# An earlier table load in the last layer's two norms, and five steps of zero products fewer at the end, in a fused recurrent block on eight cores

## The edit

The choice of the table set looks one step ahead for the two squares of the last layer: the set of the following `ln_var` is loaded in front of the square, where it was loaded behind it. The number of loads stays. And the last five of the seven `warm` steps at the end of TensorE's list, 15 products of zeros, are gone, with their places in the list of PSUM banks.

```diff
@@ PE_ORDERS, last layer
-            down:3_a warm:22 centre2_a warm:23 var2_a warm:27 warm:17 warm:20 warm:16 warm:21 warm:26 warm:32
+            down:3_a warm:22 centre2_a warm:23 var2_a warm:27 warm:17
@@ BANK_STEPS: warm:21, warm:16, warm:26, warm:32 and warm:20 are taken out of their banks
@@ block.scalar
             table = None
             for place, (kind, layer, h, b) in enumerate(order):
-                if (table is None or kind not in SERVES[table]) and any(kind in k for k in SERVES.values()):
+
+                user = order[place + 1][0] if layer == LAST and kind in ("square1", "square2") else kind
+                if (table is None or user not in SERVES[table]) and any(user in k for k in SERVES.values()):
                     table = max(SERVES, key=lambda name: served(name, place))
                     sc.preload_act_table_set(table)
```

More of the change, by code:

```diff
@@ L332, in recurrent_attention_gated_by_experts @@
             """warm:2 first_average:0 k:3_a v:0_a v:3_a v:6_a k:0_b k:6_b q:2_b out:0_b up:1_a var2_a var1_b up:2_b
-            warm:18 warm:26 warm:29 warm:32""",
-            """warm:9 first_centre:2 q:4_a v:1_b q:1_b out:0_a var1_a pair_up:1 turn_weights warm:20 warm:22 warm:24
+            warm:18 warm:29 """,
+            """warm:9 first_centre:2 q:4_a v:1_b q:1_b out:0_a var1_a pair_up:1 turn_weights warm:22 warm:24
             warm:25 warm:27 experts_out:0""",
```

## The computation

```python
xn = layernorm(x)                                   # x is 2 x 1024 x 128
for i in range(8):                                  # the recurrent block, layer by layer
    Q  = elu(x @ Wq[i] + bq[i]) + 1                 # 16 heads x 64, seen as 8 blocks of 128
    K  = elu(x @ Wk[i] + bk[i]) + 1
    V  = x @ Wv[i] + bv[i]
    KV, sumK = sum_s(K * V), sum_s(K)
    att = Q * KV / (Q * sumK + 1e-6)
    x = layer_norm(gelu(att @ Wo[i] + bo[i]) + x) * ln1_s[i] + ln1_b[i]
    h = gelu(gelu(x @ W1[i] + b1[i]) @ W2[i] + b2[i])
    x = layer_norm(h + x) * ln2_s[i] + ln2_b[i]
s = x
g = silu(experts(xn))                               # 32 experts, top 4, one shared expert
out = x_in + s * g
```

## The kernel as it stood

| what | value |
|---|---|
| time, median of 3 runs | 583.88 us (583.59 to 584.15) |
| the profiled execution's own time | 583.99 us |
| its span on the slowest core, and the spans of all eight | 582.2 us; 579.5 to 582.2 us |
| granted TensorE clock, by core | 0.997 to 1.000 |
| busy share: TensorE, VectorE, ScalarE, GpSimd | 97%, 85%, 81%, 19% |
| table loads of ScalarE (L711) | 49, 62.9 us, 1283 ns each |
| first norm of the last layer: `gelu_y`, `sum1`, `square1` start at | 565.17, 565.68, 566.96 us |
| second norm: `gelu_down`, `sum2`, `square2` start at | 574.22, 574.73, 576.01 us |
| idle time of ScalarE just before `square2`, and what ended it | 1.31 us, the product of `centre2` |
| last scaling, last addition, issue of the store of the output | 578.57, 579.03, 579.49 us |

### Its profile

One profiled execution on the slowest core, in us unless ns is written; L12 is line 12 of the kernel. 1 busy time (PEld: TensorE's weight loads), 2 busy tenths in 40 slices (PEclk: granted clock), 3 DMA queues, 4 the chain that ended last, 5 costly groups with the idle time before them and its releaser, 6 DMA issues. The chain is left out here.

```text
span 582.2 us, 7418 instructions; the slowest of 8 cores (579.5 to 582.2 us)
## 1 busy us (share of the span) xinstructions
PE 562.4 (97%) x2024; PEld 370.6 (64%) x2024; DVE 495.5 (85%) x1228; ACT 474.5 (81%) x750; POOL 109.0 (19%) x116
## 2 busy tenths in 40 slices
PE   8999999999999999999999999999999999999999
PEld 6776547755467545775457755477554686458877
DVE  3999869996999958999599995999959999768961
ACT  5589777997869978799787997879978699787675
POOL 1101250003500035000350003500134200240010
PEclk9999999999999999999999999999999999999999
DMA  8630121000015000600006000050000500030000
GB/s 220 168 115 0 56 82 45 1 1 0 0 42 170 2 0 10 198 1 1 1 12 193 4 2 0 15 194 1 1 0 18 162 29 1 10 133 17 2 0 9
DMA packets 15608, 27.90 MB, mean 48 GB/s; under 512 B 2192, under 2 KB 4944, under 8 KB 15312
## 3 DMA queue, kind: packets, MB, share of 16 engines
q1 hardware_dynamic: 14704, 26.39, 14.7%
q10 hardware_dynamic: 864, 1.06, 0.6%
HBM read 27.27 MB, written 0.16 MB: 47 GB/s over the span
## 5 line engine op out<-in xcount | busy, mean ns | idle before, releaser
L719 ACT ACTIVATE phi_k<-bank,bias_k_exp 128x512 int32<-128x512 f32 x128 | 87.3, 689 | 36.5 <-PE bank L549 34.4
L588 PE MATMUL bank<-query,wo_scaled 128*128 128x512 f32 (+1 forms) x240 | 104.1, 581 | 0.0
L919 DVE SCALAR_TENSOR_TENSOR phi_k<-bank,bias_k,phi_k 128x512 f32<-128x512 f32 x128 | 93.2, 745 | 2.7 <-ACT phi_k L719 2.5
L928 DVE CUSTOM_DVE_ANT_0 phi_k<-phi_k,bank 128x512 f32<-128x512 f32 x128 | 86.4, 680 | 0.6 <-PE bank L549 0.3
L937 DVE SCALAR_TENSOR_TENSOR query<-bank,bias_q,query 128x512 f32<-128x512 f32 (+1 forms) x120 | 86.4, 727 | 0.5
L728 ACT ACTIVATE query<-bank,table_f 128x512 f32<-128x512 f32 (+1 forms) x120 | 79.6, 685 | 7.8 <-PE bank L549 7.2
L733 ACT ACTIVATE query<-query,slope 128x512 f32<-128x512 f32 (+1 forms) x120 | 82.7, 725 | 2.4 <-DVE slope L947 1.4
L588 PEld LDWEIGHTS bank<-query,wo_scaled 128*128 128x128 f32 x240 | 44.6, 190 | 46.4 <-issue 39.7
L737 ACT ACTIVATE query<-query 128x512 f32<-128x512 f32 (+1 forms) x120 | 71.4, 635 | 0.1
L711 ACT ACT_TABLE_LOAD x49 | 62.9, 1283 | 0.9
L850 POOL TENSOR_TENSOR wo_scaled_sum<-wo_scaled 128x512 f32<-128x512 f32 x8 | 11.1, 1386 | 256.9 <-DVE wo_scaled L971 256.9
(11 more groups left out here) (165 smaller groups left out, 1009.5 us busy)
## 6 DMA issues: line engine op xcount, KB each, us to landing
raw_k<-in_wqkv SPq DMA_DIRECT2D x16, 256.0 KB, 9.3
raw_v<-in_wqkv SPq DMA_DIRECT2D x16, 256.0 KB, 9.6
wo<-in_wo SPq DMA_DIRECT2D x16, 256.0 KB, 9.0
raw_q<-in_wqkv SPq DMA_DIRECT2D x14, 256.0 KB, 9.5
w<-in_w SPq DMA_DIRECT2D x1, 2176.0 KB, 13.1
up<-in_ff SPq DMA_DIRECT2D x8, 256.0 KB, 9.0
ff<-in_ff SPq DMA_DIRECT2D x8, 256.0 KB, 9.0
spread<-expert_weights SPq DMA_DIRECT2D x16, 128.0 KB
```

The costliest lines, as they stand in the source:

```text
L588: pe.matmul(bank_of(kind, 0, h)[:, 0:n], wg[:, b, :], query[u % RING_Q][:, 0:n], start=(b == 0), stop=(b == CB - 1)).then_inc(out_done[h], 1)
L719: sc.activation(phi_k[u % RING_K][:, :].bitcast(I32), bank_of("k", b, h)[:, :], ACT.Exp, scale=1.0 / K_STEPS, bias=bias_ke[:, layer, b:b + ...
L919: v.scalar_tensor_tensor(out=place[:, :], in0=bank_of("k", b, h)[:, :], scalar=bias_k1[:, layer, b:b + 1], in1=place[:, :].bitcast(I32), o ...
L928: v.tensor_tensor_reduce(place[:, :], place[:, :], bank_of("v", b, h)[:, :], 1.0, 0.0, ALU.mult, ALU.add, part_kv[:, h, b:b + 1]).then_inc ...
```

## Measured

Run time stayed within half a per cent, down by 0.24%.

The changed kernel takes 582.78 us (median of 18 runs), the kernel before 584.33 us in the runs beside it. The ratio is 0.9976, with a 95% interval of 0.9969 to 0.9984: 1.40 us faster (584.33 x 0.0024), between 0.93 and 1.81. The medians are of all runs, while the ratio, and the means over cores further down, leave out those in which a die ran at a lower clock, so that the ratio is not quite the quotient of the two medians. The forecast was 582.3 us, between 581.7 and 583.1.

What follows compares the result with a forecast made beforehand. The last 17 us were taken as one chain through the three engines, with TensorE's products of zeros outlasting the output's landing. Terms 0.35 + 0.45 + 0.8 = 1.6 us gave 583.88 - 1.6 = 582.3 us, range 581.7 to 583.1.

Steps and rivals of the forecast that it cites:

- The load fits ahead of the square: Last layer's norms: ScalarE idles 1.31 us before the square, the load takes 1.28, so the square stays where it is.
- The first norm: Last layer's first norm: 0.5 us freed on the chain, 0.35 us counted, because TensorE works through nine products of zeros.
- The second norm: Last layer's second norm: nothing stands in TensorE's way after the averaging product, so 0.45 us arrive at the output store.
- The end: Kernel's end: with 15 products of zeros gone, the landing of the output sets the end, 0.8 us more gained.
- the earlier chain is worth nothing while the five steps are there: Last layer to kernel end: the earlier chain gains nothing unless the five steps go; with them gone both terms show.

## Afterwards

### Why the prediction was right, and which of its steps were off

The forecast was 1.6 us faster; measured is 1.40 us faster (0.93 to 1.81), and 1.62 us less within each core of the profiled executions, from the last layer's `gelu_y` to the end of the span.

- **The main cause** is two things that need each other. ScalarE's table load of 1.28 us no longer stands between the square and the logarithm in either norm of the last layer (1.69 to 1.18 us from square to logarithm in the first, 1.70 to 1.24 in the second), and TensorE's products of zeros no longer outlast the landing of the output (2.76 to 2.12 us from the issue of the store to the end). With the loads moved alone the time from `gelu_y` of the last layer to the end of the span fell by 0.53 us, with the five steps gone alone by 0.60, with both by 1.62: the 0.46 us of the second norm appear only when TensorE doesn't hold the end.
- **The load fits ahead of the square.** It was forecast from 1.31 us of idle time against a load of 1.28, and it held: the square starts 1.78 us after `gelu_y`, as before (1.79). The Trainium skill, "ScalarE: Activation LUTs", section "What ACT_TABLE_LOAD costs", gives a load about 1283 ns and every switch a drain of about 1380 ns on top. The trace agrees on the load (1283 ns each); the drain isn't seen here: in the kernel before, the load began 0.01 us behind the square's end (567.35 and 567.36), and the logarithm 0.01 us behind the load's end (568.64 and 568.65).
- **The first norm was put too low.** Of 0.5 us freed, 0.35 was counted, because TensorE had been idle only 0.32 us before the feed-forward part's first product and nine products of zeros stand ahead of it. All of it arrives, 0.52 us (9.05 to 8.53 from `gelu_y` to `gelu_down`). With three of the nine products taken out of the changed kernel that stretch stayed at 8.53 us. The step that failed took the end of a row of products as the moment when TensorE is free: in the changed kernel that row ends at 571.47 by the trace, and the next product begins already at 571.31. It begins 0.50 us after VectorE's last operation begins, where it was 0.45 before, and the GELU behind it starts no later (1.16 us after VectorE's operation in all three kernels). So the idle time of 0.32 us was not all the room there was, and the delay that was left, 0.05 us, did not reach the GELU; why it didn't is not shown. The Trainium skill, "Perfetto Trace Analysis", section "Tensor Engine Instruction (MATMUL, LD_WEIGHTS)", says that the profiler estimates the end of such an instruction, from its size and a delay of the SBUF. The overlap of 0.16 us (571.31 to 571.47) fits that; no run here measures the real end.
- **The second norm was right**: 0.45 us forecast, 0.46 measured (5.26 to 4.80 from `gelu_down` to the store).
- **The end was put too high.** The whole closing wait of 0.8 us for TensorE was counted. A wait of 0.2 us stays in its place on every core, when TensorE has long been done, and 0.64 us were gained. That remainder was there before as well: the span ended 0.2 to 0.3 us after TensorE's last product on every core of the kernel before. TensorE did set the end: 15 further products of zeros lengthened the time within a core by 3.42 us and the device time by 4.50 (3.33 to 5.72).
- **One sentence was wrong**: that the earlier chain is worth nothing while the five steps are there. With the loads alone the time within a core still fell by 0.53 us, because the products of zeros stand behind the second norm's averaging product and start earlier by what the first norm gains. It had no part in the sum.
- The errors of 0.17 us down and 0.16 us up cancelled, and that the sum came out within 0.02 us of the traces' 1.62 is luck. The device times can't resolve either part alone: -0.12 us (-0.64 to +0.41) for the loads and -0.23 us (-0.82 to +0.35) for the steps. The mean span of all cores over all executions does: -0.49 us (-0.69 to -0.29) for the loads and -0.39 (-0.70 to -0.06) for the steps. That both are real rests on this and on the traces, where the eight cores of each kernel agree to 0.02 us up to the store, and where the time behind it lies apart: 2.71 to 2.81 us on the cores of the kernel before, 2.06 to 2.34 with the steps gone alone.

### What to carry to other kernels

A table load belongs in the idle time ahead of the last operation that runs under either set, not directly ahead of the one that needs it; compare the load with that idle time, and credit only what the next producer leaves (here 0.5 of 1.28 us, since the averaging product took the rest). Filler work at the end of an engine's list is free only until the output has landed: find which of the two waits closes the span, and expect that shortening one alone moves the end only as far as the other. For a change of half a microsecond in 580, durations within a core between two fixed operations show what the time of the slowest core can't, and the mean span of all cores over all executions can confirm it.

### What the runs showed of the hardware beyond the forecast

- A row of TensorE's products can overlap in the trace with the next one, by 0.16 us (571.47 against 571.31). The idle time that the trace gives between two such rows is then smaller than the room there is: 0.32 us was shown, a chain earlier by 0.5 us delayed the next product by only 0.02 to 0.05 us over the cores, and the GELU behind it not at all.
- The closing wait that is put down to TensorE never fell below 0.2 us, even with its last product done 0.45 us before the store was issued (579.34 and 579.79). What the 0.2 us are is not shown.
- The eight cores of one execution reach the same step of the last layer up to 3.6 us apart (562.89 to 566.46), with the same program. Their mean granted clocks of 0.997 and 1.000 hide a part of the reason: on four cores of the changed kernel the granted clock fell to 0.50, the lower level of 1.2 GHz, for some 3 us around 163, on core 7 from 163.5 to 166.5 us. TensorE of core 7 had been busy for 0.68 of the 3 us ahead of 162, and then without a gap. These cores took 75.2 to 75.5 us from `gelu_y` of the second layer to that of the third, the four others 73.9 to 74.1. Why only some cores fall isn't shown. A further 1.7 us lie between the cores as early as `gelu_y` of the first layer (61.10 to 62.80), and where they come from is open. From the last layer's `gelu_y` to the end of the span the cores of the changed kernel differ by 0.1 us.
